# Products of the identity with itself in the tensor engine's waits, in an eight-core attention and feed-forward kernel

## The chip, the cores and the metric

The kernel runs on the eight cores of one Trainium2 chip, all with the same program and each on a batch entry of its own; no core waits for another. The metric is the device time in microseconds (us) of the slowest core. An engine's work is told by its name in the profile: PE is the tensor engine's matmul, PEld its weight load, DVE the vector engine, ACT the scalar engine, POOL GpSimd and SP the queue that starts the transfers. [...]

## The reference

For an input `x` of 256 tokens by 256 per core (fp32):

```python
h = rmsnorm(x, norm1_w)
q, k, v = (silu(short_conv(h @ w, conv)) for w, conv in (wq, wk, wv))   # 32 heads of 128
g = -exp(A_log) * softplus(h @ f_a @ f_b + dt_bias)
beta = sigmoid(h @ b_w)
o = kda(l2norm(q) / sqrt(128), l2norm(k), v, g, beta)   # a gated delta rule over time
og = o * sigmoid(h @ g_a @ g_b)
y = x + (rmsnorm(og) * onorm_w) @ wo
y = y + (silu(h2 @ w1) * (h2 @ w3)) @ w2                # h2 = rmsnorm(y, norm2_w)
x = layernorm(x + y)
out = layernorm(x + down(silu(gate(x)) * up(x)))        # scaled ternary weights, 704 wide
```

The step of `kda` is `S = S * exp(g); S += beta * k (v - k S); o = q S`. The kernel computes it in chunks of 128 tokens: products of decayed keys and queries, the inverse of a triangular matrix for each chunk, and a state that goes from the first chunk to the second.

## The kernel before

Two heads make a step; there are 16 (`STEPS`). Every engine has a program of its own, an order written out by hand, and semaphores join them. PE runs its instructions in that order. The kernel has three parts.

*The prologue.* SP starts the loads: `x`, the identity `ident`, `n1w`, `fa` and more, each with its count on a semaphore (`turn_in` for the identity, `n1w` and `fa`). ScalarE, VectorE and GpSimd normalise `x` into `h_tok`. PE transposes it with the identity (L655), ScalarE copies that into `hT`, PE multiplies by `fa` (`low_projection`, L662), VectorE copies the result into `faT`, and PE makes four decay projections with `f_b` (`decay_projection`, L350), between the first projections of k, q and v (`project`, L369). VectorE and ScalarE then do the decays, the short convolutions (`taps`, which counts `conv_ready`) and the silu (`silu_ready`), ScalarE squares k and q, and PE's `sums(0)` (L386, L390) waits for these squares. VectorE's `decay_x` counts `g_x`.

*The slots.* `run_slots` calls `slot(t, front, middle, back, outp, last, ahead)` on each engine for t up to 18. In a slot PE works on up to five steps at once: it projects step t+1 (`front`), sums step t (`middle`), does the levels of products and of the inverse for step t-1 (`back`: `pairs_level`, L423; `inverse_p`, L442 to L450; `inverse_xt`, L476 to L485; `inverse_x`, L458; `gate`, L497), the state and output of step t-2 (`outp`: `turn_k`, L506; `first_u`, L515; `first_state`, L524; `state_k`, L532; `second_u`, L540; `outputs`, L550 and L552) and the output product of step t-3 (`last`: `z_sums`, L562; `output_product`, L574). From slot 15 on there is no next step to project, and the parts fall away one by one: slot 16 has `back`, `outp` and `last`, slot 17 `outp` and `last`, slot 18 `last` alone. Between these PE waits for ScalarE's copies out of PSUM and for VectorE.

*The feed-forward parts.* `feed_forward` is a second block. For each of two parts PE waits for normalised tokens, transposes them (L1458), waits for ScalarE's copy `f_hT`, and then runs the up projections (L1479) and down projections (L1467) of eight and of six units back to back. A layer norm stands between the parts and at the end.

Of the kernel before, what the change touches and what calls it, by code (L numbers as in the profile page):

```python
# [20 lines left out]
P = 128  # L21
# [66 lines left out]

def load_ffn_matrix(sp, ins, w, done, name):

    sp.dma_start(w[name][:, :, :], ins[name].rearrange("(k p) f -> p k f", p=P)).then_inc(done, 16)
# [13 lines left out]
def attention(nc, ins, ctx, bank, x_sb, y_sb, ident, n2w, powers, onorm, ffn_w):  # L105
# [3 lines left out]
    def sem(name):  # L109
        return ctx.enter_context(nc.semaphore(name))  # L110
# [30 lines left out]
    x_in = sem("x_in")  # L141
    turn_in = sem("turn_in")
# [116 lines left out]
    with nc.Block() as block:  # L259
        @block.sync  # L260
        def _(sp):
# [15 lines left out]
            sp.dma_start(ident[:, :], ins["identity"]).then_inc(turn_in, 16)  # L277
# [60 lines left out]
        def _(pe):  # L338
# [197 lines left out]
            def second_u(s):  # L536

                pe.wait_ge(r1_ready, s + 1)
                for b in range(2):
                    mm = pe.matmul(MB[0][:, chunk(b)], X[:, s % 2, 1, chunk(2 * b + 1)], r1[:, b, :], start=True, stop=True)  # L540
                mm.then_inc(u1_mm, 1)
# [36 lines left out]
            def slot(t, front, middle, back, outp, last, ahead):  # L578
                f, m, b, o, l = t + 1, t, t - 1, t - 2, t - 3
                a = (t // GROUP + 1) * GROUP  # L580
                if outp:
                    inverse_p(6, o)
# [4 lines left out]
                if front:  # L587
                    project(0, f)
                if outp:
                    turn_k(o)  # L590
                if back:
                    pairs_level(1, b)
                if outp:
                    first_u(o)
                if last:
                    z_sums(l)
# [4 lines left out]
                if back:  # L601
                    pairs_level(2, b)
                    inverse_xt(1, b)
                if last:
                    output_product(l, 0)
                if outp:
                    state_k(o)
                if back:
                    inverse_p(2, b)
                    pairs_level(3, b)  # L610
                    inverse_xt(2, b)
                if outp:
                    second_u(o)
                if last:
                    output_product(l, 1)
                if back:
                    inverse_p(3, b)
                    pairs_level(4, b)
                    inverse_xt(3, b)
                if outp:  # L620
                    outputs(o)
# [4 lines left out]
                if front:  # L626
                    project(1, f)
                if back:
                    pairs_level(5, b)
                    inverse_xt(4, b)  # L630
                if front:
                    project(2, f)
                if back:
                    pairs_level(6, b)
                    inverse_p(5, b)
# [15 lines left out]
            pe.wait_ge(turn_in, 16 * 3)  # L651
            pe.wait_ge(h_done, TILES)
            for k in range(KD):
                for n in range(TILES):
                    mm = pe.transpose(bank[k][:, n * P:(n + 1) * P], h_tok[:, n, k * P:(k + 1) * P], ident[:, :])  # L655
                mm.then_inc(hT_mm, 1)
            pe.wait_ge(hT_done, KD)
# [7 lines left out]
            low_projection(0, fa)  # L665
            pe.wait_ge(low_copied, 1)
# [13 lines left out]
            project(2, 0)  # L680
            sums(0)
# [4 lines left out]
            pairs_level(1, 0)  # L686
            inverse_p(1, 0)
# [26 lines left out]
        def _(act):  # L714
# [237 lines left out]
            act.wait_ge(turn_in, 16 * 3)  # L952
# [448 lines left out]
def feed_forward(nc, ins, out, ctx, bank, x_sb, y_sb, ident, n2w, powers, ffn_w):  # L1401
# [41 lines left out]
    with nc.Block() as block:  # L1443
# [8 lines left out]
        def _(pe):  # L1452
            for s in range(2):
                src = (h2, x2)[s]
                for n in range(TILES):
                    pe.wait_ge((h2_done, ln_done)[s], n + 1)
                    for k in range(KD):
                        mm = pe.transpose(TU[k][:, n * P:(n + 1) * P], src[:, n, k * P:(k + 1) * P], ident[:, :])  # L1458
                        if n == TILES - 1:
                            mm.then_inc(turned, 1)  # L1460

# [154 lines left out]
```

## Time and profile before

| | |
|---|---|
| Time, median of 3 runs | 580.2 us (579.79 to 582.11) |
| The profiled execution | 582.56 us |
| Its span, slowest core (core 0) | 580.8 us |
| Spans of the eight cores | 563.8 to 580.8 us |
| Mean granted clock of the eight cores | 0.917 to 0.943 |
| Busy in core 0's span | PE 494.6 us, DVE 390.1, ACT 289.8, POOL 234.3 |

The time is the slowest core's, so what one core gains counts only until another is the slowest. The span goes from the first to the last instruction of a core; about 1.8 us of the profiled execution lie outside it. PE is busy in 85% of core 0's span, but a matmul at a granted clock of 0.50 is busy for about twice as long, so a busy PE is not yet a PE that does more work.

### The profile page before, as it was taken

Reading aid. Unit: us, or ns where it says so; the run is one execution under the profiler, and the core shown is the slowest. Engines: PE = TensorE matmul, PEld = TensorE weight load, DVE = VectorE, ACT = ScalarE, POOL = GpSimd, SP = SyncE. Lnnn points to the kernel's source line nnn. Section 1 sums busy time; section 2 is a strip of 40 time slices with the busy share of each in tenths; the row PEclk is TensorE's granted clock in tenths of the full one; section 3 lists DMA queues with packets and bytes.
Section 4 is the critical chain, followed back from the end, with each engine's and each line's share of the span. In section 5 each row is a group of like instructions: output and inputs, shape, how many; then the busy total and the mean of one; then the engine's idle time right before and its main releaser. Section 6 shows DMA issues by size and latency. Waiting matters only on the chain. (4 is left out here: it accounts for less than half of the span.)

```text
span 580.8 us, 26541 instructions; the slowest of 8 cores (563.8 to 580.8 us)
## 1 busy us (share of the span) xinstructions
PE 494.6 (85%) x11364; PEld 405.3 (70%) x11364; DVE 390.1 (67%) x1026; ACT 289.8 (50%) x703; POOL 234.3 (40%) x320
## 2 busy tenths in 40 slices
PE   4757989889897989898989897989899879858985
PEld 3646777677686767787878776878677767647763
DVE  1766868887586779687877895777778747132334
ACT  3642546864445466755464665555556444521110
POOL 3041553345354543364555542546355555200000
PEclk9876989999699999899999997999999989677878
DMA  7994011121212111212121111011100000000000
GB/s 174 285 273 112 2 48 41 29 68 30 65 31 76 30 58 29 67 31 67 31 76 32 58 29 58 29 59 31 58 13 21 5 21 3 2 1 2 0 0 19
DMA packets 23541, 30.02 MB, mean 52 GB/s; under 512 B 4672, under 2 KB 16000, under 8 KB 23424
## 3 DMA queue, kind: packets, MB, share of 16 engines
q1 hardware_dynamic: 23424, 28.31, 16.8%
q8 instruction: 91, 1.49, 1.1%
q14 instruction: 26, 0.21, 0.1%
HBM read 28.04 MB, written 0.26 MB: 49 GB/s over the span
## 5 line engine op out<-in xcount | busy, mean ns | idle before, releaser
L1312 POOL TENSOR_TENSOR ksuf<-ksuf,totals 128x256 f32<-128x256 f32 x96 | 69.6, 725 | 194.8 <-PE bank L423 194.8
L1026 DVE SCALAR_TENSOR_TENSOR conv<-bank,conv_all,conv 128x253 f32<-128x253 f32 (+2 forms) x288 | 124.7, 474 | 9.8 <-ACT conv L754 2.2
L369 PE MATMUL bank<-hT,w_qkv 128*128 128x256 f32 x384 | 106.1, 423 | 1.5 <-issue 1.2
L369 PEld LDWEIGHTS bank<-hT,w_qkv 128*128 128x128 f32 x384 | 75.9, 208 | 13.8 <-issue 1.6
L1073 DVE TENSOR_TENSOR kq<-kq,totals 128x512 f32<-128x512 f32 x96 | 73.5, 766 | 15.2 <-PE bank L423 15.1
L423 PE MATMUL bank<-kq,ksuf 128*32 128x32 f32 (+2 forms) x2944 | 69.6, 208 | 9.8 <-issue 7.5
L423 PEld LDWEIGHTS bank<-kq,ksuf 128*32 128x32 f32 (+1 forms) x2944 | 53.4, 118 | 29.0 <-issue 24.4
L754 ACT ACTIVATE conv<-bank,conv_all 128x256 f32<-128x256 f32 x96 | 40.3, 472 | 43.4 <-PE bank L369 43.0
L799 ACT ACTIVATE X_low<-bank 128x64 f32<-128x64 f32 x64 | 14.5, 226 | 65.7 <-PE bank L476 65.6
L476 PE MATMUL bank<-X_low,IP_low 32*32 32x16 f32 x2048 | 31.6, 182 | 14.9 <-issue 9.6
L1092 DVE COPY_PREDICATED low<-masks_low,bank 128x128 f32<-128x128 int32 x80 | 28.1, 351 | 21.8 <-PE bank L423 21.7
L442 PE MATMUL bank<-X_low,low 32*32 32x16 f32 x2048 | 30.7, 182 | 13.5 <-issue 5.8
L574 PE MATMUL bank<-w_on,z_T 128*128 128x256 f32 x128 | 37.5, 419 | 2.4 <-DVE y_sb L1144 1.0
L442 PEld LDWEIGHTS bank<-X_low,low 32*32 32x32 f32 x2048 | 23.7, 109 | 22.4 <-issue 15.2
L476 PEld LDWEIGHTS bank<-X_low,IP_low 32*32 32x32 f32 x2048 | 24.8, 109 | 20.5 <-issue 15.8
L1312 POOL TENSOR_TENSOR ksuf<-ksuf,decay 128x256 f32<-128x256 f32 x16 | 19.6, 1225 | 41.7 <-DVE kq L1073 38.9
L1315 POOL TENSOR_TENSOR totals<-totals 128x128 f32<-128x128 f32 (+4 forms) x80 | 36.1, 451 | 0.0
L1144 DVE SCALAR_TENSOR_TENSOR y_sb<-bank,f_norm,y_sb 128x256 f32<-128x256 f32 x64 | 27.8, 477 | 10.1 <-PE bank L574 9.2
L1134 DVE STREAM_TRANSPOSE X_low<-X_low 128x128 f32<-128x128 f32 x64 | 19.7, 307 | 16.1 <-ACT X_low L799 15.8
L1321 POOL TENSOR_TENSOR kq<-ksuf,decay 128x512 f32<-128x512 f32 x16 | 20.3, 1272 | 22.8 <-ACT ksuf L770 22.8
L1100 DVE SCALAR_TENSOR_TENSOR IP_low<-bank,eye_low 128x64 f32<-128x64 f32 x64 | 14.1, 220 | 22.8 <-PE bank L442 22.5
L785 ACT ACTIVATE X<-X_low 32x256 f32<-32x256 f32 x64 | 26.6, 416 | 1.4 <-DVE X_low L1134 0.5
(156 smaller groups left out, 1000.9 us busy)
## 6 DMA issues: line engine op xcount, KB each, us to landing
w_qkv<-in_w_qkv SPq DMA_DIRECT2D x48, 256.0 KB, 3.8
w_o<-in_wo SPq DMA_DIRECT2D x16, 256.0 KB, 2.8
w<-in_w SPq DMA_DIRECT2D x3, 1024.0 KB, 10.6
g_b<-in_g_b SPq DMA_DIRECT2D x16, 128.0 KB, 2.2
f_b<-in_f_b SPq DMA_DIRECT2D x12, 128.0 KB, 3.9
gate_T<-in_gate SPq DMA_DIRECT2D x1, 704.0 KB, 12.2
up_T<-in_up SPq DMA_DIRECT2D x1, 704.0 KB, 11.9
down_T<-in_down SPq DMA_DIRECT2D x1, 640.0 KB, 11.7
```

The costliest lines, as they stand in the source:

```text
L369: mm = pe.matmul(PJ[i % 2][:, e * S:(e + 1) * S], w_qkv[:, s % 2, i, k, e * HD:(e + 1) * HD], hT[:, k, :], start=(k == 0), stop=(k == KD - 1))
L423: mm = pe.matmul(ab_view(l)[c:c + w, :, n, into], ksuf[:, s % 2, n * P + c:n * P + c + w], rhs[:, :, :, 1, :], start=True, stop=True)
L442: mm = pe.matmul(PB[rows, n * HB:(n + 1) * HB], low[rows, l, n * BLK:(n + 1) * BLK], halves(X_low[rows, s % 2, 0, n * BLK:(n + 1) * BLK], ...
L476: mm = pe.matmul(XTB[rows, n * HB:(n + 1) * HB], IP_low[rows, l - 1, n * BLK:(n + 1) * BLK], halves(X_low[rows, s % 2, 1, n * BLK:(n + 1) ...
L574: mm = pe.matmul(MB[1][:, n * D:(n + 1) * D], z_T[:, chunk(2 * i + n)], w_on[:, i, :], start=True, stop=True)
L754: op = act.activation(conv[:, i, e * S:(e + 1) * S], PJ[i % 2][:, e * S:(e + 1) * S], ACT.Copy, scale=conv_all[:, i, head, TAPS - 1:TAPS])
L1026: op = dve.scalar_tensor_tensor(out=acc, in0=PJ[i % 2][:, e * S:(e + 1) * S - back], scalar=conv_all[:, i, head, TAPS - 1 - back:TAPS - ba ...
L1073: dve.tensor_tensor(view, view, tot.unsqueeze(1).unsqueeze(3).to_broadcast([P, 2, r, m]), ALU.mult).then_inc(kq_up, 1)
L1092: dve.copy_predicated(out, mask, src).then_inc(b_ready, 1)
L1144: op = dve.scalar_tensor_tensor(out=y, in0=MB[1][:, n * D:(n + 1) * D], scalar=f_norm[:, 2 * i + n:2 * i + n + 1], in1=y, op0=ALU.mult, op ...
L1312: pool.tensor_tensor(view, view, right.unsqueeze(2).to_broadcast([P, right.shape[1], m]), ALU.mult).then_inc(ks_up, 1)
L1315: pool.tensor_tensor(total(s, l + 1), tot[:, :, 0], tot[:, :, 1], ALU.mult).then_inc(total_up, 1)
```

## The change

A new helper gives PE products of the identity with itself. Their results go to a PSUM bank that is free at that place and nobody reads them. Calls stand in the prologue (8, 3 and 3), before the first sums (5, 8 and 4, each behind a wait that is new there), in slot 0's levels (5), in slots 15 to 18, and at the start of both feed-forward parts (8, 2 and 3 each; the last hunk of the diff, in `feed_forward`). The identity's load gets a semaphore of its own, `ident_in`, so that PE can begin when it lands; `turn_in` now counts two loads.

```diff
+def keep_warm(pe, times, into, ident):
+    for _ in range(times):
+        pe.matmul(into[:, 0:P], ident[:, :], ident[:, :], start=True, stop=True)
...
-            sp.dma_start(ident[:, :], ins["identity"]).then_inc(turn_in, 16)
+            sp.dma_start(ident[:, :], ins["identity"]).then_inc(ident_in, 16)
...
             def slot(t, front, middle, back, outp, last, ahead):
+                drain = t >= STEPS
                 if outp:
                     inverse_xt(6, o)
                 if front:
                     project(0, f)
+                if drain:
+                    keep_warm(pe, 2, PJ[0], ident)
                 if outp:
                     turn_k(o)
                 if back:
                     pairs_level(1, b)
                 if outp:
                     first_u(o)
+                if drain and not back:
+                    keep_warm(pe, 4, PJ[0], ident)
                 if last:
                     z_sums(l)
...
                     inverse_xt(1, b)
+                if drain and not outp:
+                    keep_warm(pe, 3, PJ[0], ident)
                 if last:
                     output_product(l, 0)
...
                     inverse_xt(2, b)
+                if drain:
+                    keep_warm(pe, 2, PJ[0], ident)
                 if outp:
                     second_u(o)
+                if drain and not outp:
+                    keep_warm(pe, 3, PJ[0], ident)
                 if last:
                     output_product(l, 1)
...
                     inverse_xt(3, b)
+                if drain and outp and not back:
+                    keep_warm(pe, 2, PJ[0], ident)
                 if outp:
                     outputs(o)
...
                     project(1, f)
+                if back and drain:
+                    keep_warm(pe, 2, PJ[0], ident)
                 if back:
                     pairs_level(5, b)
                     inverse_xt(4, b)
                 if front:
                     project(2, f)
+                if back and t >= STEPS - 1:
+                    pe.wait_ge(conv_ready[2], STEPS)
+                    keep_warm(pe, 2, PJ[0], ident)
                 if back:
                     pairs_level(6, b)
+                if back and t >= STEPS - 1:
+                    keep_warm(pe, 3, PJ[0], ident)
+                if back:
                     inverse_p(5, b)
...
-            pe.wait_ge(turn_in, 16 * 3)
+            pe.wait_ge(ident_in, 16)
+            keep_warm(pe, 8, bank[7], ident)
+            pe.wait_ge(turn_in, 16 * 2)
             pe.wait_ge(h_done, TILES)
...
+            keep_warm(pe, 3, bank[7], ident)
             pe.wait_ge(hT_done, KD)
...
             low_projection(0, fa)
+            keep_warm(pe, 3, bank[7], ident)
             pe.wait_ge(low_copied, 1)
...
             project(2, 0)
+            pe.wait_ge(g_x, GROUP)
+            keep_warm(pe, 5, XB, ident)
+            pe.wait_ge(conv_ready[0], 1)
+            keep_warm(pe, 8, XB, ident)
+            pe.wait_ge(silu_ready[0], 1)
+            keep_warm(pe, 4, XB, ident)
             sums(0)
...
             pairs_level(1, 0)
+            keep_warm(pe, 5, PB, ident)
             inverse_p(1, 0)
...
-            act.wait_ge(turn_in, 16 * 3)
+            act.wait_ge(turn_in, 16 * 2)
...
             for s in range(2):
                 src = (h2, x2)[s]
+                keep_warm(pe, 8, TG[0], ident)
                 for n in range(TILES):
...
+                    if n == 0:
+                        keep_warm(pe, 2, TG[0], ident)
+                keep_warm(pe, 3, TG[0], ident)
```

## Rows read from the trace of the kernel before

**Rows 1.** The page: the span, and the granted clock in 40 slices.
```profile
span 580.8 us, 26541 instructions; the slowest of 8 cores (563.8 to 580.8 us)
...
PEclk9876989999699999899999997999999989677878
```
**Rows 2.** Timeline of core 0's prologue: start us, us, engine, line, operation [idle before <-releaser].
```profile
6.53 1.09 PE L655 MATMUL bank<-ident,h_tok 128*128 128x128 f32 x4 [6.53 <-DVE h_tok L1251]
...
10.29 0.42 DVE L1253 COPY faT<-bank 128x256 f32<-128x256 f32 x1 [3.91 <-PE bank L662]
...
11.34 2.05 PE L350 MATMUL bank<-faT,f_b 128*128 128x256 f32 x4 [1.08 <-DMA f_b<-in_f_b]
...
12.75 3.32 PEld L369 LDWEIGHTS bank<-hT,w_qkv 128*128 128x128 f32 x8
...
17.55 1.70 PEld L369 LDWEIGHTS bank<-hT,w_qkv 128*128 128x128 f32 x8
...
18.03 0.88 DVE L1002 TENSOR_SCALAR soft<-bank,dt_all 128x256 f32<-128x256 f32 x2 [3.57 <-PE bank L350]
...
31.15 0.62 ACT L770 ACTIVATE ksuf<-conv 128x512 f32<-128x512 f32 x1
...
33.68 0.40 PE L386 MATMUL bank<-ones,prods 128*32 128x8 f32 x16 [8.32 <-ACT prods L778]
...
44.94 0.62 PE L442 MATMUL bank<-X_low,low 32*32 32x16 f32 x32 [3.81 <-DVE low L1092]
```
**Rows 3.** DMA issues near 1.24 and 3.71 us: size, us from issue to landing.
```profile
ident<-in_identity SPq DMA_DIRECT2D x1, 64.0 KB, 2.6
...
f_b<-in_f_b SPq DMA_DIRECT2D x1, 512.0 KB, 7.5
```
**Rows 4.** Stretches of core 0: length, busy of PE, PEld, DVE, ACT, POOL, granted clock, DMA.
```profile
455.10:482.25 27.15, 22.58 (x670) 18.84 (x671) 14.85 (x44) 11.78 (x30) 14.62 (x20) 0.87 0.06 14
482.25:503.45 21.20, 17.90 (x537) 15.31 (x535) 10.46 (x26) 9.96 (x27) 8.53 (x13) 0.88 0.01 3
503.45:521.30 17.85, 12.89 (x111) 9.71 (x110) 4.84 (x12) 4.38 (x11) 2.01 (x2) 0.69 0.00 1
...
525.88:529.20 3.32, 3.32 (x8) 2.69 (x9) 0.00 (x0) 0.00 (x0) 0.00 (x0) 0.50 0.00 0
...
536.50:550.50 14.00, 14.00 (x55) 11.88 (x54) 3.78 (x9) 1.54 (x4) 0.00 (x0) 0.81 0.00 0
...
555.77:559.90 4.13, 4.13 (x10) 3.29 (x11) 0.00 (x0) 0.32 (x1) 0.00 (x0) 0.50 0.00 0
```
**Rows 5.** The same of core 3: steps 13 to 14, and its first feed-forward part.
```profile
446.30:469.89 23.59, 19.62 (x670) 16.41 (x670) 13.81 (x41) 11.89 (x31) 14.58 (x20) 1.00 0.06 16
...
516.00:539.00 23.00, 19.32 (x90) 16.25 (x88) 9.44 (x26) 3.31 (x9) 1.20 (x2) 1.00 0.00 1
```
**Rows 6.** The same of core 4: steps 14 to 15, and to the feed-forward part.
```profile
480.83:499.79 18.96, 16.22 (x536) 13.81 (x534) 10.70 (x30) 9.93 (x27) 8.07 (x13) 1.00 0.01 3
499.79:515.20 15.41, 10.04 (x112) 7.62 (x110) 4.84 (x12) 4.37 (x12) 2.02 (x2) 0.86 0.00 1
```
**Rows 7.** Timeline of core 0 from slot 16 to slot 18.
```profile
496.40 1.06 PE L423 MATMUL bank<-kq,ksuf 128*64 128x128 f32 x8 [1.06 <-ACT high L825]
...
498.12 0.80 PE L447 MATMUL bank<-X,high 128*64 128x32 f32 x16 [0.66 <-ACT X L785]
...
503.99 1.22 PE L515 MATMUL bank<-r_tok,X 128*128 128x128 f32 x4
...
505.77 1.19 PE L524 MATMUL bank<-u_tok,k_tok 128*128 128x128 f32 x4
...
514.39 0.44 PE L562 MATMUL bank<-ones,z_sq 128*32 128x8 f32 x32 [1.44 <-ACT z_sq L875]
```
**Rows 8.** Timeline of core 0: the first transposes of both feed-forward parts.
```profile
524.04 1.11 PE L1458 MATMUL bank<-ident,h 128*128 128x128 f32 x4 [3.99 <-DVE h L1533]
...
553.68 0.69 PE L1458 MATMUL bank<-ident,x 128*128 128x128 f32 x2 [2.62 <-DVE x L1560]
```

More of the change, by code:

```diff
@@ L141, in attention @@
     x_in = sem("x_in")
+    ident_in = sem("ident_in")
     turn_in = sem("turn_in")
```

## The prediction

> **What bounds the kernel now.** I read the page first. PE's granted clock is not level: in the 40 slices it stands at 9 through most of the middle, with single dips, and goes down to 6 to 8 in the first slices and in the last sixth [rows 1]. (It reads 9 or 10 in the very first slices only because the record begins with its first change, at about 17 us: before that the matmuls themselves are at the low pace, below.) So there are two regimes: a steady state in which PE is dense, and two ends in which PE waits for other engines and its clock falls. The added lines lie in the ends only, so the middle is left as it is.
>
> Then the timeline of the prologue [rows 2], to get the price of the clock. Eight weight loads for 256-column matmuls take 3.32 us from 12.75 us on and the same eight take 1.70 us from 17.55 us on: 0.415 and 0.213 us each, a factor of 1.95. [...] What follows is serial: VectorE waits 3.57 us for a matmul of L350 at 18.03 us, and PE then stands 8.32 us until ScalarE's squares let the first sums start at 33.68 us. The clock is low again after that wait.
>
> Then the stretches by clock [rows 4 to 6]. I cut the end at the transposes of `turn_k` (L506), which come once a slot. Between those of steps 13 and 14 core 0 takes 27.15 us at a mean clock of 0.87; core 3, at 1.00, takes 23.59 us. Between those of 14 and 15 core 0 takes 21.20 us at 0.88 and core 4, at 1.00, takes 18.96 us. From there to the feed-forward part core 0 takes 17.85 us at 0.69, core 4 15.41 us at 0.86. The same instructions, so the difference is the clock. The feed-forward parts each begin with matmuls at 0.50: 3.32 us and 4.13 us of back-to-back work [rows 4].
>
> **The price of one product.** A projection of four matmuls stands in the trace as eight instructions [rows 2], so an fp32 matmul is two. A product of 128 columns is two instructions of 128 columns: half of 0.415 and 0.213 each, so 0.42 us at 1.2 GHz and 0.21 us at 2.4 GHz. I count 36 products up to slot 0, 5 in slot 15, 11 in slot 16, 10 in slot 17, 14 in slot 18, 26 in the feed-forward parts: 102. Matmuls go in order, so a product costs nothing where PE would have waited for another engine and its full price where it would not. The added waits (on `g_x`, `conv_ready`, `silu_ready`) hold up only what stood behind a later wait already: `sums(0)` waits for the squares, which come after the silu. `ident_in` splits a wait; the order of the transfers is untouched.
>
> **Prologue to the first sums.** The identity lands 2.6 us after its issue at 1.24 us, at 3.84 us [rows 3]. Eight products at 0.42 us last until 7.2 us, so the transposes begin 0.7 us later than 6.53 us at worst. That is covered: `faT` is ready at 10.71 us and the next matmuls wait until 11.34 us for `f_b`, which lands at 3.71 + 7.5 = 11.2 us [rows 2, 3]. Without that cover it would cost 0.7 us. With the six products behind the transposes and behind the `fa` projection PE is busy almost throughout from 3.9 us to 11 us, so I take it to be at 2.4 GHz when `f_b` lands; before, it rose only after the dense stretch from 11.34 us to 16.6 us. Twelve instructions at 0.415 us (four of L350, eight of L369) then take 0.213 us: 12 x 0.202 = 2.4 us. VectorE's wait of 3.57 us shows that this is on the path. I take 2.2 us off (bounds: 0 if the clock is not up, 2.7 if all of the chain moves).
>
> **From the first sums to slot 0.** Thirteen products fall into the wait that ends at 33.68 us (13 x 0.21 = 2.7 us of 8.32 us), four come after the silu that starts at 31.15 us, 1.8 us before the squares end; at 0.42 us they take 1.7 us and just fit. Five fall into the wait of 3.81 us before 44.94 us. All hidden. They are too few for those waits to hold the clock surely: 0.5 us off, between +0.5 and -2.
>
> **Slot 15.** Two products before `pairs_level(6)` and three behind it. The same places in slot 16 show waits of 1.06 us and 0.66 us [rows 7], for 0.43 and 0.64 us at 2.4 GHz: hidden. Core 3 says what a held clock is worth: 27.15 - 23.59 = 3.6 us. I take 2.9 us off (bounds 0 and 3.6).
>
> **Slot 16.** A held clock gives 21.20 - 18.96 = 2.2 us. But six of the eleven products (two behind `inverse_xt(6)`, two behind `inverse_xt(2)`, two before `pairs_level(5)`) stand where PE is dense: 6 x 0.21 = 1.3 us on the path. Sum 1.0 us off (bounds: 1.3 worse, or 2.6 worse if the clock is low; 2.2 better if hidden).
>
> **Slots 17 and 18.** All serial: PE, ScalarE, PE, VectorE. Core 4 is 2.4 us faster at 0.86; at 1.00 I add 1.1 us (its 15.41 us have 0.14 x 15.41 x 2 = 4.3 us at 0.50, about half of it PE's own work on the path, which halves). Against this stand products queued ahead of needed work: four behind `first_u`, where 0.56 us pass between the end of L515 and the start of L524 and `z_sums` already takes 0.4 (0.65 us), two before `outputs` (0.43 us), and about 0.5 us in three smaller places. The six before the last `z_sums` cost nothing: PE waits 1.44 us there; all of these in [rows 7]. Sum -3.5 + 1.6 = 1.9 us off (bounds 0 and 3.5; +4 if each costs 0.42 us).
>
> **Feed-forward parts.** The eight products of the first begin while PE would wait 3.99 us for `h2` [rows 8], of which some 2.7 us lie behind the block's start: hidden, and the clock should be up when 3.32 us of matmuls at 0.50 start, which gives 1.7 us. In the second the eight (1.7 us) lie in PE's wait of 2.62 us for the layer norm [rows 8], and 4.13 us at 0.50 become 2.07 us: 1.8 us off after 0.25 us for risk. The two products between the transposes may show: 0.2 us each, inside these figures. The granted 0.81 in 14.00 us of the first part [rows 4] I leave as it is; if it vanished, a further 14 x 0.19 = 2.6 us would go, if it covered both parts from their start about 4 us would come.
>
> **Sum.** 2.2 + 0.5 + 2.9 + 1.0 + 1.9 + 1.7 + 1.8 = 12.0 us off a span of 580.8 us. That profiled execution took 582.56 us, 1.8 us more than its span, and 2.4 us more than the median of the plain runs, 580.2 us. The terms are differences, so I take them from the median: 568.2, say **568 us**.
>
> The time is that of the slowest of eight cores, whose spans go from 563.8 to 580.8 us [rows 1]. Core 0 comes to the transposes of step 13 at 455.1 us and core 3 at 446.3 us [rows 4, 5]: even the middle differs between cores by 9 us, by dips of the clock at no fixed place. These fall anew, and the slowest core after may be another one: 3 us either way, an estimate from these 9 us.
>
> **Rivals.** (1) *The products do not hold the clock in the slots*: they are few against waits that add up to several us. Then the slots give nothing and cost 2 us, the prologue and the feed-forward parts still give 2.2 + 3.5: 580.2 - 3.7 = 576.5 us. Against it: core 3 held 1.00 through slot 15 with no product at all [rows 5]. 0.12. (2) *The clock's third value takes part of the gain.* Core 0 is granted 0.81 for 14 us of dense feed-forward work while core 3 is granted 1.00 in its own [rows 4, 5]. With all cores dense sooner it may come on more of them and last through both parts and the prologue: 568 + 4 = 572 us. 0.15. [...] (3) *Slower: the products run at 1.2 GHz in PE's queue.* If the clock is low on entry to slot 16, each costs 0.42 us: 2.6 us in slot 16, about 4 us in slots 17 and 18, and eight last 3.4 us where 2.7 us are free, 0.7 us in the first feed-forward part: 580.2 + 7.3 - 2.2 (prologue) = 585 us. It decides from slot 16 on, if slot 15's five products leave the clock low. 0.03.
>
> **How the numbers follow.** My forecast (563 to 573 us) has 0.68, the rivals 0.12, 0.15 and 0.03, and 0.02 is left for a gain beyond 563. The range that holds 8 in 10 takes in the forecast with the 3 us of the slowest core and the limiter's case, and leaves out most of rivals 1 and 3: 562 to 576 us. A change of 0.5% (2.9 us) is about what can be told from none. Faster by more than that (under 577.3 us): 0.68 + 0.15 + 0.02 + two thirds of rival 1 = 0.93. Within: 0.04. Slower: 0.03.
>
> **What would show it.** In the prologue the loads of L369 at about 12.3 us take 1.7 us for eight and the first sums start near 31.5 us. The distances between the last transposes of `turn_k` are near 24 and 20 us, and 16 us to the feed-forward part, at a clock of 0.95 or more. The first matmuls of both feed-forward parts stand 0.21 us apart. Wrong if: the clock reads 0.50 at those places; 0.81 spreads; or PE's order makes VectorE and ScalarE wait behind products in slots 16 and 17.

## The result, and the profile after

The changed kernel took 577.57 us (median of 20 runs, 573.60 to 596.66), the kernel before 581.56 us (20 runs): ratio 0.9935, 95% interval 0.9912 to 0.9959. That is 0.65% or some 4 us less, where 12 us were forecast; 577.6 lies above the range. In two later sets of runs (e8 and e15 below) the same kernel was slower than before: 1.012 (1.0063 to 1.0177) and 1.0089 (1.005 to 1.0129). The ratios leave out executions in which one die stood out as slower; a stretch of low clock that comes on both dies is in them.

The profiled execution took 573.6 us, the shortest of the 20 and 4 us under their median. Its page answers to [rows 1]:

```profile
span 571.8 us, 26949 instructions; the slowest of 8 cores (563.1 to 571.8 us)
...
PEclk9876999969999999899999999999899998999998
```

The last sixth stands at 8 and 9 where it stood at 6 to 8. The dips of the middle are there still, in other slices. The stretches of core 0, as in [rows 4] (length, busy PE, PEld, DVE, ACT, POOL, granted clock): slots 15, 16, 17 with 18, the first feed-forward part from its first matmuls, the second, and then from the first `f_b` matmul to the first sums and from there to the first `turn_k`:

```profile
455.77:482.53 26.76, 23.08 (x685) 19.37 (x686) 15.27 (x43) 12.04 (x31) 13.93 (x20) 0.94 0.05 14
482.53:503.16 20.63, 19.18 (x558) 16.45 (x557) 10.51 (x28) 9.93 (x27) 8.06 (x13) 1.00 0.01 3
503.16:518.55 15.39, 13.53 (x156) 12.12 (x155) 4.84 (x12) 4.00 (x11) 2.01 (x2) 1.00 0.00 1
...
523.17:546.87 23.70, 22.77 (x113) 20.05 (x113) 9.35 (x25) 3.07 (x8) 0.85 (x2) 1.00 0.00 0
548.81:571.80 22.99, 16.34 (x73) 12.91 (x72) 9.26 (x24) 2.83 (x6) 1.18 (x2) 0.93 0.04 12
12.39:32.12 19.73, 17.03 (x86) 15.23 (x87) 15.45 (x33) 14.18 (x27) 1.72 (x2) 0.83 0.94 286
32.12:74.03 41.91, 35.95 (x803) 29.02 (x803) 29.52 (x80) 13.89 (x36) 17.02 (x23) 0.83 0.42 122
```

From slot 16 on core 0's granted clock, the share of TensorE's full clock as the profile gives it, is 1.00, as meant, up to its last matmul; the 0.93 of the second part comes from 568.8 us on, where no matmul is left. (Cores 4 to 7 read 0.81 for 5 us near 527 us.) "2.4 GHz" and "1.2 GHz" in the prediction are names for the two paces of 0.213 and 0.415 us a weight load [rows 2]; the traces give shares, 1.00 and 0.50, and no frequency. Slot 15 is not at 1.00 throughout: 0.94 and 26.76 us. The same stretches as means over the eight cores of the profiled executions, in us (cut at the first `f_b` matmul, the first sums, the first transposes of `turn_k` of steps 0, 13, 14 and 15, the start of the feed-forward block, and the first transposes of its second part):

| stretch | before | after | change | forecast |
|---|---|---|---|---|
| start to first `f_b` matmul | 11.5 | 11.7 | +0.2 | 0 |
| to the first sums | 21.7 | 19.5 | -2.2 | -2.2 |
| to `turn_k(0)` | 41.2 | 42.5 | +1.3 | -0.5 |
| the middle, to `turn_k(13)` | 375.9 | 377.0 | +1.1 | 0 |
| slot 15 | 26.5 | 27.2 | +0.7 | -2.9 |
| slot 16 | 21.1 | 20.8 | -0.3 | -1.0 |
| slots 17 and 18 | 17.3 | 15.4 | -1.9 | -1.9 |
| feed-forward part 1 | 30.9 | 28.7 | -2.2 | -1.7 |
| part 2 to the end | 26.9 | 24.9 | -2.0 | -1.8 |
| sum | 573.0 | 567.7 | -5.3 | -12.0 |

The ends came as forecast; the four stretches between them did not. (One execution gives the middle's 1.1 us no great weight: single cores of the kernel before differ by 12 us from the first sums to the end of slot 15. The experiments below decide.) Two timelines of the changed kernel's core 0 show why (start, length, engine, line, operation, idle before it and its releaser): one on the way from the first sums to `turn_k(0)`, and slot 15.

```profile
59.48 0.24 PE L449 MATMUL bank<-X_low,low 32*32 32x16 f32 x6 [0.21 <-DVE X_low L1173]
61.17 0.42 PE L449 MATMUL bank<-X_low,low 32*32 32x16 f32 x26 [1.44 <-issue]
```
```profile
470.87 0.25 PE L483 MATMUL bank<-X_low,IP_low 32*32 32x16 f32 x8
472.55 0.38 PE L483 MATMUL bank<-X_low,IP_low 32*32 32x16 f32 x24 [1.42 <-issue]
472.85 0.92 PE L92 MATMUL bank<-ident 128*128 128x128 f32 x4
473.99 1.94 PE L430 MATMUL bank<-kq,ksuf 128*64 128x128 f32 x8 [0.23 <-ACT high L864]
475.86 1.29 PE L92 MATMUL bank<-ident 128*128 128x128 f32 x6
```

In the middle of 32 equal matmuls, with nothing to wait for ("issue"), TensorE stands still for 1.4 us: at its matmul number 722 on core 0, and in other places at 1095, 1221, 1973, 2100, 2725 and so on, 124 to 127 apart or a multiple of that. Before, such pauses (0.2 to 1.9 us on core 0) stood at 1347, 1972, 2098, 2471, 2597, 2724: the same grid, to one matmul. The last of these, in the trace before:

```profile
149.34 0.51 PE L442 MATMUL bank<-X_low,low 32*32 32x16 f32 x22
150.88 0.34 PE L442 MATMUL bank<-X_low,low 32*32 32x16 f32 x10 [1.03 <-issue]
```

It is a grid of instruction numbers, so it stays where it is when instructions are put in ahead of the code: the 36 products up to slot 0 are 72 matmul instructions, and all later code meets the pauses 72 matmuls sooner than before. A pause costs its own time and, at some places, the clock: in slot 15 it comes just ahead of the five products, core 0's clock reads 0.50 from 473.2 to 476.6 us, and `pairs_level(6)` (the eight of L430) takes 1.94 us instead of 1.06 (e3, below).

The page has a queue that goes with this:

```profile
q8 instruction: 92, 1.51, 1.1%
```

92 packets of 16.4 KB; the 23,136 matmuls and weight loads of TensorE, divided by 92, are 251, which is 126 matmuls with their loads. So I read the pauses as TensorE out of instructions until the next packet is there. The times of the packets in the trace bear that out. Over the eight cores the changed kernel has 280 idle stretches above 0.2 us that are put down to issue; 24 of them are 0.3 us long and stand at three places (1804, 4596 and 7388) that move with the code: the first and the last stood at 1732 and 7316 before. Of the other 256, 254 end 1.15 to 1.65 us after a packet of this queue has landed. Of the 3271 waits above 0.2 us that the traces of all 19 kernels put down to an engine or a transfer, 5% end so. No run changed the packets themselves, and why some come in time and others late stays open: core 0 has 36 such pauses for its 92 packets, up to 2.7 us long.

### The profile page after: what moved, and what is told of

Same layout as the page of the kernel before. It is cut to its first block and busy times, and to the rows that moved or that the text cites. A ratio compares the mean times of both kernels' runs of the same rounds, so it can differ in the third digit from the quotient of the medians.

```text
span 571.8 us, 26949 instructions; the slowest of 8 cores (563.1 to 571.8 us)
## 1 busy us (share of the span) xinstructions
PE 504.3 (88%) x11568; PEld 420.3 (74%) x11568; DVE 390.4 (68%) x1026; ACT 288.5 (50%) x703; POOL 232.5 (41%) x320
## 5 line engine op out<-in xcount | busy, mean ns | idle before, releaser
L1351 POOL TENSOR_TENSOR ksuf<-ksuf,totals 128x256 f32<-128x256 f32 x96 | 68.3, 712 | 198.3 <-PE bank L430 198.3
L1112 DVE TENSOR_TENSOR kq<-kq,totals 128x512 f32<-128x512 f32 x96 | 73.5, 766 | 17.9 <-PE bank L430 17.7
L376 PEld LDWEIGHTS bank<-hT,w_qkv 128*128 128x128 f32 x384 | 75.1, 205 | 11.5
L430 PE MATMUL bank<-kq,ksuf 128*32 128x32 f32 (+2 forms) x2944 | 68.3, 207 | 4.6 <-issue 3.9
L430 PEld LDWEIGHTS bank<-kq,ksuf 128*32 128x32 f32 (+1 forms) x2944 | 52.7, 117 | 25.3 <-issue 21.8
L92 PE MATMUL bank<-ident 128*128 128x128 f32 x204 | 32.1, 307 | 8.5 <-DMA ident<-in_identity 4.5
L92 PEld LDWEIGHTS bank<-ident 128*128 128x128 f32 x204 | 28.8, 215 | 10.2 <-DMA ident<-in_identity 4.5
L581 PE MATMUL bank<-w_on,z_T 128*128 128x256 f32 x128 | 35.2, 398 | 0.0
## 6 DMA issues: line engine op xcount, KB each, us to landing
w<-in_w SPq DMA_DIRECT2D x3, 1024.0 KB, 12.5
```

What stands on the lines that cost most here:

```text
L92: pe.matmul(into[:, 0:P], ident[:, :], ident[:, :], start=True, stop=True)
L376: mm = pe.matmul(PJ[i % 2][:, e * S:(e + 1) * S], w_qkv[:, s % 2, i, k, e * HD:(e + 1) * HD], hT[:, k, :], start=(k == 0), stop=(k == KD - 1))
L430: mm = pe.matmul(ab_view(l)[c:c + w, :, n, into], ksuf[:, s % 2, n * P + c:n * P + c + w], rhs[:, :, :, 1, :], start=True, stop=True)
L581: mm = pe.matmul(MB[1][:, n * D:(n + 1) * D], z_T[:, chunk(2 * i + n)], w_on[:, i, :], start=True, stop=True)
L1112: dve.tensor_tensor(view, view, tot.unsqueeze(1).unsqueeze(3).to_broadcast([P, 2, r, m]), ALU.mult).then_inc(kq_up, 1)
L1351: pool.tensor_tensor(view, view, right.unsqueeze(2).to_broadcast([P, right.shape[1], m]), ALU.mult).then_inc(ks_up, 1)
```

## The experiments

A step s below runs from `turn_k(s)` to `turn_k(s+1)`; its length is the mean of the eight cores of the profiled execution. Theory A was formed from the above: the early products move the code against the pauses. Where the text speaks of 8-column products, this helper makes them:

```
def shift_blocks(pe, times, into, ident):
    for _ in range(times):
        pe.matmul(into[:, 0:GAP], ident[:, :], ident[:, 0:GAP], start=True, stop=True)
```

**First set: the parts of the change, and the shift without it.** e1 is the kernel before with `shift_blocks(pe, 36, XB, ident)` behind `project(2, 0)`; e2 the changed kernel with 27 more of them ahead of the first sums; e3 the changed kernel without its 36 early products; e4 the kernel before with those 36 alone.

> The kernel before with 36 products of only 8 columns in PE's wait ahead of the first sums: the same 72 matmul instructions that the change adds ahead of slot 1, hidden in a wait of 8 us and too short to matter to the clock. Theory A (pauses of PE put down to issue stand at fixed counts of its instructions; the added instructions move them to other places of the code, and the clock's dips of the middle with them): the dips come where the changed kernel has them (the slots that turn k of steps 0, 1, 8 and 9), the stretch from the first sums to the first turned k grows by about 1 us and the middle by about 1 us; time 582 to 585 us. Rival B (the dips of the middle fall at no fixed place): dips as in the kernel before (steps 2, 5, 9) or spread, time 581.6 us within 0.3%.

> The changed kernel with 27 more products of 8 columns behind the thirteen in the wait ahead of the first sums, so that 126 matmul instructions stand ahead of slot 1 that the kernel before does not have, instead of 72. Theory A: the pauses fall on the same places of the code as in the kernel before, so the dips of the middle stand at steps 2, 5 and 9 again, the stretch to the first turned k takes 41 us instead of 42.5 (mean of the cores) and the middle 376 instead of 377; with the ends' gains kept the time is 575 us (573 to 576.5). Rival B: as the changed kernel, 577.6 us.

> The change without its 36 products ahead of slot 1 (the identity's semaphore stays). Theory A: the middle as in the kernel before, slots 17 and 18 at 15.4 us and the feed-forward parts at 24.1 and 23.0 us as in the changed kernel; the prologue's 2.2 us are lost but the 2.4 us of moved pauses are not paid: 576 to 578 us, no slower than the changed kernel. Rival B (the prologue's gain is whole in the time): 579.8 us.

> Only the 36 products ahead of slot 1. Theory A: the first sums start 2.2 us earlier, and this is lost again up to step 13: 580.5 to 582.5 us, no change that can be told. Rival B: 2.2 us faster, 579.4 us.

Measured: e1 586.65 us, 1.008 (1.0042 to 1.0119); e3 575.08 us, 0.9897 (0.9859 to 0.9935); e4 587.17 us, 1.0119 (1.0059 to 1.0179); e2 579.7 us, for which there is no ratio, its profiled execution 570.4 us. So the early products, alone, make the kernel slower although they take 2.2 us off the prologue, and the change is better without them. How much of that the grid does can't be read from these times: e1's 36 products did not fit their wait and put the first sums 2.0 us later (35.1 us after the start for 33.2 in before, means of eight cores), e2's 27 put them 2.9 us later than in the changed kernel, and in e4 10 of 28 pairs of cores had a low mean clock (of which more below; e1 had 1 of 48). In the profiled executions of e1 to e4 the clock never reads 0.81, and their steps show the grid, here with the later kernels that belong to the table (us, means of eight cores):

| kernel | shift | step 1 | step 2 | step 4 | step 8 | step 9 | slot 15 |
|---|---|---|---|---|---|---|---|
| before | 0 | 29.2 | 30.1 | 32.3 | 30.8 | 31.6 | 26.5 |
| e3 | 0 | 29.1 | 29.5 | 33.0 | 30.5 | 31.8 | 24.9 |
| e10 (e3 again) | 0 | 29.4 | 29.1 | 32.6 | 30.2 | 32.0 | 25.7 |
| e2 | 126 | 28.6 | 29.9 | 32.9 | 30.4 | 31.4 | 25.5 |
| e9 | 126 | 29.7 | 30.4 | 33.1 | 30.3 | 31.8 | 25.8 |
| changed | 72 | 32.6 | 27.2 | 30.9 | 33.7 | 29.4 | 27.2 |
| e1 | 72 | 33.1 | 27.3 | 30.8 | 34.8 | 29.0 | 27.2 |
| e4 | 72 | 33.0 | 27.7 | 30.5 | 34.4 | 29.3 | 27.6 |
| e13 | 72 | 33.6 | 27.7 | 31.0 | 34.2 | 28.9 | 28.4 |

A shift of 126 gives the steps of no shift. In sum, from the first sums to the end of slot 15, on the mean of the cores: 443.6, 442.1, 441.1 and 440.1 us at a shift of 0 (before, e3, e10, e17), 439.5 at 126 (e2), and 446.7, 448.9 and 447.9 at 72 (changed, e1, e4). The same in rows, steps 1, 2, 8 and 9 of core 0, first of the changed kernel, then of e3 with slot 15 behind them (the column behind POOL is the granted clock):

```profile
105.31:138.96 33.65, 29.01 (x696) 23.80 (x695) 23.57 (x59) 20.10 (x49) 14.96 (x19) 0.85 0.15 43
138.96:165.69 26.73, 24.85 (x695) 20.73 (x694) 20.91 (x57) 14.85 (x38) 13.86 (x19) 1.00 0.17 53
309.25:344.04 34.79, 30.90 (x712) 24.67 (x710) 25.68 (x69) 19.12 (x44) 13.29 (x19) 0.95 0.12 37
344.04:372.79 28.75, 24.91 (x695) 20.80 (x694) 23.61 (x59) 20.14 (x49) 14.97 (x19) 1.00 0.14 44
```
```profile
105.11:134.90 29.79, 24.85 (x696) 20.51 (x695) 23.58 (x59) 20.23 (x49) 14.97 (x19) 1.00 0.18 47
134.90:165.71 30.81, 26.57 (x695) 21.78 (x694) 21.05 (x57) 14.79 (x38) 13.91 (x19) 0.94 0.17 46
312.74:344.17 31.43, 29.09 (x711) 23.61 (x710) 25.48 (x69) 19.17 (x44) 13.81 (x19) 1.00 0.16 41
344.17:377.84 33.67, 28.99 (x695) 23.98 (x694) 23.66 (x59) 20.20 (x49) 14.98 (x19) 0.85 0.14 40
457.55:482.80 25.25, 21.68 (x685) 18.22 (x685) 14.30 (x43) 12.24 (x32) 14.59 (x20) 1.00 0.05 15
```

The kernel before has 1.00 in its step 1 too, and 0.85 in step 9:

```profile
105.33:134.31 28.98, 24.85 (x696) 20.50 (x694) 23.52 (x59) 20.28 (x49) 14.98 (x19) 1.00 0.19 51
341.84:375.43 33.59, 29.17 (x695) 24.13 (x694) 23.66 (x59) 20.26 (x49) 14.99 (x19) 0.85 0.12 38
```

The clock goes with the pause: step 1 has 0.85 where the grid is shifted by 72 and 1.00 where it is not; step 9 the other way round. In slot 15 of e3 the pauses lie elsewhere, the five products come in time and `pairs_level(6)` takes its 1.06 us:

```profile
472.87 0.44 PE L449 MATMUL bank<-X_low,low 32*32 32x16 f32 x31 [0.56 <-issue]
...
474.23 0.71 PE L92 MATMUL bank<-ident 128*128 128x128 f32 x4
475.38 1.06 PE L430 MATMUL bank<-kq,ksuf 128*64 128x128 f32 x8 [0.44 <-DVE kq L1102]
476.37 0.94 PE L92 MATMUL bank<-ident 128*128 128x128 f32 x6
```

**Second set: other shifts, with all products kept.** The extra 8-column products stand in two waits of TensorE, before `inverse_p(1, 0)` and before `inverse_xt(2, 0)`: 15 and 12 (e5), 16 and none (e6), 20 and 15 (e7).

> The changed kernel with 27 more products, of 8 columns, in two waits of TensorE between the first sums and slot 1 (2.5 and 1.75 us idle there). Together with the 36 early products they push all later code back by 126 matmul instructions, the distance at which the pauses stand, so the pauses fall on the same places of the steps as in the kernel before. Theory A (moved pauses set the time of the middle): the early gain of 2.2 us stays, the stretch from the first sums to the first turn_k takes 41 to 42 us, turn_k(0) to turn_k(13) 375 us on the mean of the cores (377.0 changed, 375.9 before), steps 1 and 8 take 29 and 30.6 us again (33 and 34 in the changed kernel), slot 15 25 us (27.2); about 571 us, ratio 0.982. Rival B (the early products themselves hold up the middle, by what they do and not by their number): nothing is gained over the changed kernel, steps 1 and 8 stay at 33 and 34 us, 577 to 580 us, ratio 0.993 or above.

> The changed kernel with 16 more products of 8 columns in the first of those waits: all later code stands 104 matmul instructions further back than in the kernel before. In the six kernels seen so far, a step (turn_k to turn_k) was 1.3 to 3.9 us longer whenever a pause stood within some 10 matmul instructions of its turn_k (steps 2, 4 and 9 at a shift of 0 or 126; steps 1, 3 and 8 at 72). Theory A: at 104 none of those six steps is hit; step 11 is (a pause 11 instructions behind its turn_k), and takes 29 to 31 us for 27 to 28; turn_k(0) to turn_k(13) 370 to 373 us on the mean; about 568 us, ratio 0.977. Rival B: middle 377 us, steps 1 and 8 at 33 and 34 us, ratio 0.993 or above.

> The changed kernel with 35 more products of 8 columns in the two waits: a shift of 142, that is 16 to 17 beyond one distance of the pauses. Theory A: of the steps only 7 has a pause close behind its turn_k (some 10 instructions) and takes 28 to 30 us for 26 to 27, step 2 one just ahead of it; steps 1, 4, 8 and 9 take 29, 31, 30.6 and 29 us; turn_k(0) to turn_k(13) 370 to 373 us; about 568 us, ratio 0.977. Rival B: middle 377 us, steps 1 and 8 at 33 and 34 us, ratio 0.993 or above.

Measured: e5 578.78 us, 0.9977 (0.9929 to 1.0026); e6 586.65 us, 1.0128 (1.0081 to 1.0175); e7 588.93 us, 1.0159 (1.0089 to 1.023). The times went against theory A, which had 568 to 571 us. Its single steps did come: step 11 at 30.7 us in e6 and step 7 at 30.5 us in e7, the two that were to be hit (25.8 to 28.7 in the kernels at 0 and 72); slot 15 at 25.0 us in e5. But the middle as a whole was not the 370 to 373 us expected of e6 and e7: on the two cores of e6 on which nothing else lay 376.3 and 376.7. So a shift moves much of the loss from step to step. The small products of e7 also cost time of their own: by the price found below its 70 instructions take at least 7.7 us (70 x 0.11, an estimate), in waits of 4.25 us. And something new lay over it: the granted clock stood at 0.81 from about 18 to 178 us, in pairs of cores (0 and 1, 2 and 3, ...). e9 shows it best, as it had it on four cores only (span and mean granted clock of each core):

```profile
core 0: 562.2 us, clock 0.964
core 1: 554.1 us, clock 0.969
core 2: 563.7 us, clock 0.962
core 3: 560.5 us, clock 0.960
core 4: 569.8 us, clock 0.921
core 5: 572.7 us, clock 0.919
core 6: 570.6 us, clock 0.918
core 7: 574.7 us, clock 0.909
```

The stretch from 50 to 179 us of its core 0, and of its core 4:

```profile
50.00:179.00 129.00, 116.67 (x3072) 96.39 (x3074) 97.38 (x258) 72.45 (x177) 60.02 (x81) 0.95 0.17 51
```
```profile
50.00:179.00 129.00, 123.39 (x2889) 101.14 (x2892) 91.58 (x242) 69.15 (x170) 57.23 (x77) 0.80 0.15 43
```

In the same time core 4 gets through 2889 matmuls for 3072. That is 6% of 129 us, about 8 us. In the profiles the stretch begins at 17 to 20 us in kernels with the wide products at the start and at 22 to 24 us in those without; a shorter one of about 45 us begins at 521 to 538 us, mostly in pairs that had none before (on cores 0 and 1 of e5 and of e16 it comes behind one).

**Third set: what brings 0.81 about.** e8 is the changed kernel, e9 is e5, e10 is e3; e11 is the changed kernel with its first 14 products made by `shift_blocks`.

> The changed kernel as it is, beside the next three kernels on one chip. The kernel shifted by 126 had its pauses back on the old places, and its slot 15 took 25.0 us, but in 41 of 48 readings a pair of cores (0 and 1, 2 and 3, ...) had a granted clock of 0.81 from about 18 to 178 us, which took about 10 us (572 us mean span with it, 562 without). Theory C (the products themselves bring this stretch of 0.81 about, the early wide ones above all, and more so the fewer falls of the clock interrupt them): the changed kernel shows it on most pairs here too, and its time is 580 us or more. Rival D (it belongs to the chip or the moment): all four kernels of this call and the kernel before show it equally often. Rival E (the 27 narrow products at 40 to 53 us bring it about): the changed kernel shows it on under one pair in ten, 575 to 579 us, ratio 0.990 to 0.996, and the kernel shifted by 126 on most.

> The kernel shifted by 126 matmul instructions again, on the same chip as the changed kernel. Theory C: 0.81 on at least as many pairs as in the changed kernel, mean span of the pairs without it 562 us against 570 of the changed kernel's (theory A's part). Rival D: as often as in the kernel before. Rival E: far more often than in the changed kernel.

> The change without its 36 early products, on the same chip. It showed 0.81 on 7 of 48 pairs before. Theory C: again on under one pair in five, mean span without it 564 us, about 575 us, ratio 0.988 to 0.992, the fastest of the four. Rival D: as often as the others of this call. Rival E: seldom, as in the changed kernel.

> The changed kernel with its first 14 products (ahead of the first transposes, behind them, and behind the first projection) cut to 8 columns each: as many matmul instructions, so the same places of the pauses, but less work of TensorE at 4 to 10 us. Theory C with the trigger in the first 20 us: 0.81 on clearly fewer pairs than in the changed kernel; the stretch to the first sums 20 to 21 us instead of 19.5; middle 377 us and slot 15 27 us as in the changed kernel (theory A). Rivals D and E: as often as in the changed kernel.

Measured: e8 587.32 us, 1.012; e9 580.65 us, 0.9989 (0.9949 to 1.0028); e10 572.62 us, 0.9868 (0.9817 to 0.9919); e11 586.07 us, 1.008 (1.0035 to 1.0125). Pairs at 0.81, counted over all executions by their mean granted clock, which in most kernels falls into two groups (the lower one also holds pairs at a mean of 0.78 to 0.86, too low for this stretch alone): 19 of 24, 43 of 56, 1 of 24 and 12 of 52; before 12 of 92. The kernels of one set differ so widely that rival D falls; e8 has no narrow products and shows the stretch, so E falls. e11 has far less of it, and takes 21.6 us to the first sums: all that the early products give there (2.1 us) comes from the first 14. For theory A, e9's four cores without the stretch take 41.1 us from the first sums to `turn_k(0)`, 373.9 us for the middle and 24.8 us for slot 15, for 42.5, 377.0 and 27.2 of the changed kernel in the result's profile: 7 us less with 27 small products more. Beside the four cores of e8 without the stretch, in the same set, it is 12.5 us less (439.9 for 452.4).

**Single kernels, to settle both.** e12 is the change with only the first 14 of its early products; e13 is e3 with `shift_blocks` of 24 and 12 in the two waits; e14 is e5 with the later 22 early products made narrow; e15 is the changed kernel; e16 is e12 and e17 is e3 again.

> The change with only the first 14 of its 36 early products (the 17 ahead of the first sums and the 5 behind pairs_level(1, 0) left out), so a shift of 28 matmul instructions. Theory C with the first 14 products as the trigger: the stretch to the first sums takes 19.5 to 20.5 us (21.8 without early products), and the stretch at 0.81 from about 18 us on shows on more than four in ten of the pairs; about 580 us, ratio 0.993 to 1.005. Theory C with all 36 needed: it shows on under one pair in five, and the 2 us of the prologue are won on top of the kernel with the ends alone: 571 to 574 us, ratio 0.983 to 0.988.

> The change without its early products, and with 36 products of 8 columns in two waits of TensorE between the first sums and slot 1 (3.8 and 1.9 us idle there): nothing but the places of the pauses differs from the kernel with the ends alone (ratio 0.987 to 0.990). Theory A: the middle becomes that of the changed kernel, turn_k(0) to turn_k(13) 377 to 379 us for 375 to 376, steps 1 and 8 33 and 34 us for 29 and 30.5, slot 15 27 to 29 us for 25 to 25.7; 578 to 580 us, ratio 0.994 to 0.998. Rival B (the places of the pauses don't matter): 573 to 575 us, ratio 0.987 to 0.990, steps 1 and 8 at 29 and 30.5.

> The kernel shifted by 126 with the later 22 of its 36 early products cut to 8 columns. Theory A: steps 1 and 8 at 29 and 30.5 us, middle 375 us, slot 15 25 to 26 us. Theory C, with the work of the later 22 as the trigger: the stretch at 0.81 on under one pair in ten, the stretch to the first sums at 19.5 to 20 us, mean span 561 to 563 us, 571 to 573 us, ratio 0.980 to 0.985, below the kernel with the ends alone. If the number of the products or the places of the pauses bring it about: on more than half of the pairs, ratio 0.995 to 1.0.

> The changed kernel beside the two others. Theory C (the early wide products bring the stretch at 0.81 about): on more than four in ten of its pairs, 580 us or more. If it belongs to the chip or the moment: as often as in the two others and in the kernel before of this call.

> The change with only the first 14 of its early products, again, beside the change with none of them. Theory C with the first 14 as the trigger: where the kernel before shows the stretch at 0.81 on more than one pair in ten in this call, this kernel shows it on more than half, from about 18 us on, and takes 585 us or more. If the later 22 are needed: on as few pairs as in the kernel with the ends alone. By theory A the middle takes 381 to 382 us on cores without the stretch, as in its first run, the shift being 28 again.

> The change without its early products, a third time. Theory C: the stretch at 0.81 on no more pairs than in the kernel before, and then from 22 us on or behind 520 us; about 574 us, ratio 0.985 to 0.992. If the stretch belongs to the chip or the moment: as often as in the kernel with the first 14.

| kernel | us | ratio | pairs at 0.81 | before in that set |
|---|---|---|---|---|
| e12 | 581.7 | 0.9966 (0.9935 to 0.9996) | 0 of 48 | 2 of 68 |
| e13 | 592.85 | 1.011 (1.0029 to 1.0191) | 4 to 9 of 24 | 27 of 92 |
| e14 | 580.5 | 0.9989 (0.9948 to 1.0031) | 35 of 48 | 27 of 92 |
| e15 | 586.68 | 1.0089 (1.005 to 1.0129) | 37 of 48 | 27 of 92 |
| e16 | 586.68 | 1.0127 (1.0084 to 1.017) | 33 of 56 | 7 of 68 |
| e17 | 572.71 | 0.9812 (0.974 to 0.9885) | 3 of 24 | 7 of 68 |

e13 has e3's work and the changed kernel's grid, and its steps are those of the changed kernel (table above), not e3's. Its step 1 on core 0, with the clock at 0.85:

```profile
115.19:148.68 33.49, 28.84 (x695) 23.75 (x694) 23.59 (x59) 20.12 (x49) 14.96 (x19) 0.85 0.14 43
```

Rival B falls. e13's time is no measure of that, as the price of its small products was wrong:

```profile
42.30 7.29 PE L98 MATMUL bank<-ident 128*128 128x8 f32 x48
...
57.26 3.36 PE L98 MATMUL bank<-ident 128*128 128x8 f32 x24
```

24 products of 8 columns took 7.29 us where 3.8 were idle. By the starts of the single instructions, one takes 0.11 us while the granted clock is 1.00 (up to 45.8 us) and 0.21 us at 0.50 (from there on), the same as with 128 columns in the changed kernel (0.11 and 0.21). So the small products were as dear as the wide ones. e11 then differs from the changed kernel in the columns multiplied, and in the clock: its first four `f_b` matmuls still take 2.05 us on core 2, for 1.10 in the changed kernel. Which of the two keeps the stretch away there, no run tells apart. e14 keeps the stretch on 35 of 48 pairs, so the later 22 products don't bring it about. e12 seemed to clear the first 14 too, but before had almost none in its set; e16, beside e17, has it on 33 of 56 (its groups run into each other) against 3 of 24. So the first 14 products make the stretch frequent, where it shows at all. That it also depends on the set (the changed kernel 6 of 80 in the result's runs, 19 of 24 and 37 of 48 later; e12 none, e16 33) is not explained. The chip alone does not decide it: on one chip (number 12) before itself had a low mean clock on 17 of 68 pairs in e5's set and on 2 of 68 in e12's. At their shift of 28 both e12 and e16 have step 5 at 33.2 and 33.3 us (28.4 to 29.9 at 0 and 72), and 381.7 us in the middle on e12. They also pause for 3.2 to 6.8 us at matmul 217 on every core, which the changed kernel does not, and take 45.6 and 46.8 us from the first sums to `turn_k(0)` for its 42.5; this goes with e12 gaining only 0.3% though it has no stretch at 0.81.

The version that beats both kernels is the change without its 36 early products: 0.9897, 0.9868 and 0.9812 in three sets.

## Why the prediction was wrong

- **"The added lines lie in the ends only, so the middle is left as it is", and the dips "at no fixed place".** This is the step that failed. The lines lie at the ends, but 72 matmul instructions more at the front move all later code on the grid of pauses; many of the dips have fixed places, given by it. Shown by e1, e4 and e13 against e2, e3, e9 and e10: steps 1 and 8 longer by some 3 to 5 us, steps 2, 4 and 9 shorter by 1 to 3. In sum the middle was 1.1 us longer in the profiles of the result; the whole of the moved grid, with slot 15 and the stretch to `turn_k(0)`, is 3 to 9 us by the sums above (440.1 to 443.6 us at a shift of 0, 446.7 to 448.9 at 72), 7 us by e9's four cores. Before's own trace had the pauses, as idle time put down to "issue", and I did not ask what that was.
- **Slot 15, 2.9 us.** It gave +0.7. The products stand behind a pause that the early ones had moved there. With the pauses on the old places the same five products give 0.8 to 1.6 us (e3, e10 and e17: 24.9, 25.7 and 25.3 for 26.5), so the term was also two to three times too large. Its bound of 0 was passed.
- **First sums to slot 0, 0.5 us.** +1.3 us, 0.8 beyond its bound: part of the moved grid, as the 41.1 us of e9's four cores and e3's 41.2 us show.
- **Slot 16, 1.0 us.** -0.3 on the mean, -0.6 on core 0: the clock was held at 1.00, and the products in its dense parts cost more than 1.3 us: 20.63 us on core 0, for 18.96 on core 4 before, at 1.00 and without them [rows 6]. That last is by difference and was not tried alone.
- **Prologue, 2.2 us; slots 17 and 18, 1.9; feed-forward parts, 1.7 and 1.8.** -2.2, -1.9, -2.2 and -2.0, by the mechanism given: the `f_b` matmuls at 12.39 us take 1.10 us for four instead of 2.05 [rows 2], the first sums start at 32.12 us, and the matmuls of both parts run at 1.00. The eight products before the transposes delay them to 8.07 us, 0.9 us beyond the 7.2 us worked out, as they began at 4.50 us and not at 3.84; `f_b` covers that too.
- **The slowest of eight.** The mean went down by 5.3 us in the profiled executions and the slowest by 9.0; the medians by 4.0. I took core 0's differences for those of all.
- **Rival 2, the 0.81 (the "limiter's case" of the range).** That dense work on all cores would spread it was an estimate of mine, which no run shows: in the feed-forward parts of the result's profile cores 4 to 7 read 0.81 for 5 us and cores 0 to 3 not at all (in before's cores 0 and 1 for 15 and 11 us, 4 and 5 for 5 us), in e15's cores 6 and 7 alone, for 43 and 47 us, though PE was busy on all eight for 33.3 to 34.5 of the 35 us from 530 to 565 us. 0.81 did take part of the gain, in other sets of runs than the result's and early in the kernel, and its price (4 us, in the dense ends) was too low: with some 130 us of the first third at 0.81, cores take on the mean 4 (e8), 8 (e11) and 12 us (e9) longer than the other cores of the same execution, enough to turn the sign (e8, e15). In the traces it comes and goes by pairs of cores, as on cores 0 and 1 of e16 (mean granted clock 0.891 and 0.902) beside 2 and 3 (0.961 and 0.947).

## What to carry to other kernels

Instructions put into a wait still move everything behind them (here steps 1 and 8 took 3.4 and 2.9 us longer in the profiles of the result): compare the steps of an unrolled loop before and after, and when they differ in a pattern, shift the code by a known number of instructions and look again. Filling waits to hold TensorE's clock paid at the end of this kernel, where serial work followed (slots 17 and 18 and the feed-forward parts took 6.1 us less), and not at its start, where 2.2 us were won and the kernel still took 14.7 us longer than without them in the set that had both (e8 and e10). A result from one set of runs can have the other sign in the next: time the parts apart, and more than once.

## What the runs showed of the hardware

- In the changed kernel TensorE pauses for 0.2 to 2.7 us at fixed instruction numbers, 124 to 127 matmuls (with their loads) apart or a multiple of that, the same numbers on all cores, though not each pauses at each. The queue of instruction packets moves 16.4 KB for each such distance, and 254 of 256 pauses end 1.15 to 1.65 us after a packet has landed. At matmul 217 e12 and e16 pause for 3.2 to 6.8 us.
- The granted clock had a third value, 0.81, in stretches of up to 15 us (before and the changed kernel), about 45 us (526.6 to 572.8 us on core 2 of e7) and about 160 us (17.9 to 179.4 us on core 4 of e9, broken by some short ones at other values), each on both cores of a pair (0 and 1, 2 and 3, ...).
- A product with 128 x 128 weights took as long with 8 columns as with 128: from start to start 0.11 us an instruction at a granted clock of 1.00 and 0.21 us at 0.50 (e13 and the changed kernel).
